# A graph attention layer on one core: the second norm's transposes ahead of the scores on TensorE, the second split of the gelu output ahead of the probabilities' copies on VectorE

## The chip, the cores and the metric

One Trainium2 chip, one of its cores. The metric is device time in microseconds of one execution. Durations inside an execution come from the profile of one execution.

## The reference

64 graphs of 128 nodes with 256 features go through one pre-norm transformer layer whose attention is masked and biased by the graph's 0/1 adjacency. All is float32.

```python
nx = _ln(x, ln1_g, ln1_b)
q, k, v = nx @ wq + bq, nx @ wk + bk, nx @ wv + bv           # 8 heads of 32
bias = jnp.where(adj > 0, 0.1 * adj * adj, -jnp.inf)
scores = einsum('bhqd,bhkd->bhqk', q, k) / np.sqrt(HD) + bias
attn = jax.nn.softmax(scores, axis=-1)
x1 = x + (einsum('bhqk,bhkd->bhqd', attn, v) merged @ wo + bo)
n2 = _ln(x1, ln2_g, ln2_b)
return x1 + jax.nn.gelu(n2 @ w1 + b1, approximate=False) @ w2 + b2   # 256 -> 1024 -> 256
```

## The kernel before

The graphs are taken two at a time (GG = 2), which makes 32 pairs. A pair is called g in the code and counts in steps of UNIT = 8, since semaphores count eight to a pair. Every matmul with a weight matrix is done as three fp32r matmuls of 256 columns: both operands are split into a high part (rounded to fp32r) and a low part (what is left), and `split_product` (L155) and `split_product_rows` (L160) issue low times high, high times low and high times high.

Each engine has its instructions written out by hand, first a `prologue()` and then slots. A **slot** works on several pairs at once. In the slot of pair g, TensorE computes the scores of g, weighs the values of g-1 (`before`), does the second norm's transposes and the gelu MLP's up projection of g-2 (`two_ago`) and the down projection of g-3 (`three_ago`). It also projects q, k and v of g+1 (`ahead`) and transposes the first norm of g+2. The slots run from 4 to 34. Slots 4 to 27 are a loop (L173) whose body holds two slots, so that the even slots are one copy of the code and the odd slots the other. The rest are written out.

The order on TensorE in a slot (L418) is: scores (L343, 16 matmuls over 32 rows of the array), weighing the values (L364, 16 matmuls over 32 of its columns), n2_transpose (L383, four transposes into bank 0 of `step`), down 1 and 2, project k and q, project out, project v, down 3, up 0, 1 and 2, four groups of probability transposes (L357), nx_transpose (L321), up 3, down 0. The fp32 matmuls of scores and weighing stand twice in the profile (x32).

Four rules hold the slot's beginning and end together. The scores write the `att` banks, and the copies of the transposed probabilities (probT_out, L801 to L804, on VectorE) read them, so scores(g) waits on `d_probT` for all copies of g-1. `n2_transpose` writes bank 0 of `step`, out of which gelu 3 of g-3 reads, so it waits on `a_h`; its input n2 is written by ln2_apply (L828), which signals `d_n2`. The gelu output `h` has two buffers of two chunks: gelu cc (L632, ScalarE) waits on `d_hlo` until VectorE has split chunk pair cc-2. Splitting is h_high (L834, a cast, 128x512) and h_low (L838, a subtraction, recorded as L741).

The order on VectorE at a slot's end (L916 to L930) is: y_out, h_high and h_low of pair of chunks 0, the four probT_out, h_high and h_low of pair 1, ln2_apply; the next slot begins with nxT_low, h_high and h_low of pair 2 and the scores' maxima (L783). GpSimd scales the probabilities (L263) once VectorE has inverted their sums (L799), computes the second norm's rstd (L244, L246), adds the output bias to the residual (L250), adds b2 to x1 (L256) and computes the first norm's rstd (L238, L240).

Of the kernel before, what the change touches and what calls it, by code (L numbers as in the profile page):

```python
# [29 lines left out]
def gnn_layer(nc, x, adj, vec_cols, vec_rows, wq, wk, wv, wo, w1, w2, out):  # L30
# [15 lines left out]
    with ExitStack() as ctx:  # L46
# [3 lines left out]
        def sem(name):  # L50
            return ctx.enter_context(nc.semaphore(name))
# [92 lines left out]
        s_up, a_h, d_hhi, d_hlo, s_down, d_y = (sem("s_up"), sem("a_h"), sem("d_hhi"), sem("d_hlo"),  # L144
                                                sem("s_down"), sem("d_y"))
# [166 lines left out]
        def _(pe):  # L312
# [16 lines left out]
            def project_qk(g, w, bank):  # L329
                for c in range(DC):  # L330
                    for k in range(DC):
                        mm = split_product(step[:, bank, c * T:(c + 1) * T], w, c * P, (c + 1) * P,
                                           nxT_hi[:, k, :], nxT_lo[:, k, :], k, k == 0, k == DC - 1)
                mm.then_inc(s_qk, HALF)
# [8 lines left out]
            def scores(g):  # L343

                pe.wait_ge(a_qk, g + UNIT)
                wait(pe, d_probT, g)
                for j in range(GG):
                    for hh in range(NH):
                        r0 = (hh % HC) * HD
                        c0 = j * D + (hh // HC) * P  # L350
                        mm = nc.tensor.matmul(att[:, hh % HC, c0:c0 + P],  # L351
                                              qT[r0:r0 + HD, hh // HC, j * P:(j + 1) * P],
                                              kT[r0:r0 + HD, hh // HC, j * P:(j + 1) * P], start=True, stop=True,
                                              tile_position=(r0, 0))
                mm.then_inc(s_score, UNIT)
# [8 lines left out]
            def weigh_values(g, par):  # L364
                pe.wait_ge(d_v, g + UNIT)
                for j in range(GG):
                    pe.wait_ge(d_probT, g + HALF * (j + 1))
                    for hh in range(NH):
                        p0 = (hh % HC) * HD
                        c0 = j * D + (hh // HC) * P  # L370
                        mm = nc.tensor.matmul(mix[p0:p0 + HD, c0:c0 + P], v[par][:, j, hh * HD:(hh + 1) * HD],  # L371
                                              probT[:, j, hh, :], start=True, stop=True, tile_position=(0, p0))
                mm.then_inc(s_oT, UNIT)
# [9 lines left out]
            def n2_transpose(g):  # L383
                pe.wait_ge(d_n2, g + UNIT)
                for k in range(DC):
                    for j in range(GG):
                        mm = nc.tensor.transpose(step[:, 0, k * T + j * P:k * T + (j + 1) * P],  # L387
                                                 n2[:, j, k * P:(k + 1) * P], ident[:, :])
                mm.then_inc(s_n2T, UNIT)
# [27 lines left out]

            def slot(g, par, has):  # L418
                before, ahead, two_ago, three_ago = g - UNIT, g + UNIT, g - 2 * UNIT, g - 3 * UNIT
                if has(0):  # L420
                    scores(g)
                if has(-1):
                    if has(-3):

                        pe.wait_ge(a_h, three_ago + 6)
                    else:
                        pe.wait_ge(d_x1, before)
                    weigh_values(before, 1 - par)
                if has(-2):
                    if has(-3):  # L430
                        pe.wait_ge(a_h, three_ago + 8)
                    n2_transpose(two_ago)
                if has(-3):
                    mlp_down(three_ago, 1)
                    mlp_down(three_ago, 2)
                if has(1):
                    pe.wait_ge(d_nxT, ahead + UNIT)
                    project_qk(ahead, "wk", 1)
                    if has(-2):
                        pe.wait_ge(d_n2T, two_ago + UNIT)  # L440
                    project_qk(ahead, "wq", 0)
                if has(-1):
                    project_out(before)
                if has(1):
                    if has(0):
                        pe.wait_ge(d_score, g + UNIT)
                    project_v(ahead, att[:, 0, :])
                if has(-3):
                    mlp_down(three_ago, 3)
                if has(-2):  # L450
                    if has(1):
                        pe.wait_ge(a_qk, ahead + UNIT)
                    else:
                        pe.wait_ge(d_n2T, two_ago + UNIT)
                    mlp_up(two_ago, 0, step[:, 0, :])
                    mlp_up(two_ago, 1, step[:, 1, :])
                    if has(-1):
                        pe.wait_ge(d_x1, g)
                    mlp_up(two_ago, 2, mix[:, :])
                if has(0):  # L460
                    pe.wait_ge(d_v, (ahead if has(1) else g) + UNIT)
                    prob_transpose(g, 0, 0)
                    prob_transpose(g, 0, 1)
                    prob_transpose(g, 1, 0)
                    prob_transpose(g, 1, 1)
                if has(2):
                    if has(-2):
                        pe.wait_ge(a_h, two_ago + 4)
                    elif has(1):
                        pe.wait_ge(a_qk, ahead + HALF)  # L470
                    nx_transpose(g + 2 * UNIT)
                if has(-2):
                    pe.wait_ge(a_h, two_ago + 2)
                    mlp_up(two_ago, 3, step[:, 0, :])
                    wait(pe, d_y, two_ago)
                    mlp_down(two_ago, 0)
# [262 lines left out]
        def _(dve):  # L739
# [94 lines left out]
            def h_high(g, cc):  # L834
                dve.wait_ge(a_h, g + 2 * cc + 2)
                dve.tensor_copy(h_hi[:, 2 * cc:2 * cc + 2, :], h[:, cc % 2, :, :]).then_inc(d_hhi, 2)  # L836

            def h_low(g, cc):  # L838
                dve.wait_ge(d_hhi, g + 2 * cc + 2)
                low(h_lo[:, 2 * cc:2 * cc + 2, :], h[:, cc % 2, :, :], h_hi[:, 2 * cc:2 * cc + 2, :]).then_inc(d_hlo, 2)  # L840
# [38 lines left out]
            def slot(g, par, has):  # L879
                before, ahead, two_ago, three_ago = g - UNIT, g + UNIT, g - 2 * UNIT, g - 3 * UNIT  # L880
                if has(1):
                    nxT_low(ahead)
                if has(-3):
                    h_high(three_ago, 2)
                    h_low(three_ago, 2)
                if has(0):
                    score_max(g, 0)
                    score_max(g, 1)
                if has(-1):
                    oT_low(before)  # L890
                if has(-2):
                    n2T_low(two_ago)
                if has(0):
                    score_max(g, 2)
                if has(-3):
                    h_high(three_ago, 3)
                    h_low(three_ago, 3)
                if has(0):
                    score_max(g, 3)
                if has(2):  # L900
                    ln1_apply(g + 2 * UNIT, par)
                if has(1):
                    edges(ahead)
                if has(0):
                    sums_inverse(g, 0)
                if has(3):
                    ln1_stats(g + 3 * UNIT, 1 - par)
                if has(1):
                    v_out(ahead, 1 - par, att[:, 0, :])
                if has(-1):  # L910
                    residual(before, 1 - par)
                if has(0):
                    sums_inverse(g, 1)
                if has(-1):
                    ln2_stats(before)
                if has(-3):  # L916
                    y_out(three_ago, 1 - par)
                if has(-2):
                    h_high(two_ago, 0)
                    h_low(two_ago, 0)  # L920
                if has(0):
                    probT_out(g, 0, 0)
                    probT_out(g, 0, 1)
                    probT_out(g, 1, 0)
                    probT_out(g, 1, 1)
                if has(-2):
                    h_high(two_ago, 1)
                    h_low(two_ago, 1)
                if has(-1):
                    ln2_apply(before)  # L930

# [112 lines left out]

            prologue()
            pipeline(dve, slot)


# [30 lines left out]
```

## Time and profile before

| what | value |
|---|---|
| median of 3 runs | 727.77 us (727.77 to 728.48) |
| the profiled execution | 728.57 us |
| its span, first to last instruction | 726.7 us |
| mean granted TensorE clock | 0.998 |
| TensorE matmul busy | 717.3 us, 99% |
| TensorE weight load busy | 700.9 us, 96% |
| VectorE busy | 604.4 us, 83% |
| ScalarE busy | 487.8 us, 67% |
| GpSimd busy | 283.6 us, 39% |

The names in the rows: PE is TensorE's matmuls, PEld its weight loads, DVE is VectorE, ACT ScalarE, POOL GpSimd. "L351" is a line of the kernel. A row `DVE L741 TENSOR_TENSOR h_lo<-h,h_hi` is the subtraction h_low. `x_b` is the tile x1_b2, `n` is n2. In a timeline row the number in front is the start, the next the time from the first start to the last end of the instructions merged in the row, and what stands in brackets is how long the engine sat idle before it and what ended that.

### The profile page before, as it was taken

How to read it: one execution, taken by the hardware profiler on the slowest of the kernel's cores; microseconds unless marked ns; L12 is line 12 of the kernel's file. 1: busy time of each engine (PE TensorE's matmuls, PEld its weight loads, DVE VectorE, ACT ScalarE, POOL GpSimd, SP SyncE). 2: the span in 40 equal slices, each digit the busy share in tenths (PEclk: the TensorE clock that was granted, in tenths of full speed). 3: DMA queues.
4: the chain of work that ended last, by engine and by line, in shares of the span. 5: the costliest groups of instructions: out<-in, count | busy, mean ns of one | idle time of the engine just before them, and what ended most of it. 6: DMA issues, size and time to landing. Idle time of an engine off the chain costs nothing.

```text
span 726.7 us, 22087 instructions
## 1 busy us (share of the span) xinstructions
PE 717.3 (99%) x7500; PEld 700.9 (96%) x7500; DVE 604.4 (83%) x2161; ACT 487.8 (67%) x1575; POOL 283.6 (39%) x328
## 2 busy tenths in 40 slices
PE   9899999999999999999999999999999999999998
PEld 8789999999999999999999999999999999999997
DVE  4899888888787988878888787988878888777874
ACT  3687757776576776667776576775667676667731
POOL 1354444324444233444324444233443324443310
PEclk9999999999999999999999999999999999999999
DMA  9101111101111111111101111010111101111000
GB/s 288 40 23 38 53 52 52 37 24 41 51 51 51 35 37 29 51 51 51 35 19 47 51 51 51 27 45 29 51 51 51 29 22 51 37 38 31 18 15 30
DMA packets 37539, 33.23 MB, mean 46 GB/s; under 512 B 2304, under 2 KB 37120, under 8 KB 37504
## 3 DMA queue, kind: packets, MB, share of 16 engines
q1 hardware_dynamic: 36416, 31.74, 14.1%
q10 hardware_dynamic: 1088, 1.05, 0.4%
q8 instruction: 19, 0.31, 0.2%
q14 instruction: 16, 0.13, 0.1%
HBM read 24.39 MB, written 8.39 MB: 45 GB/s over the span
## 4 chain that ended last, share of the span: by engine, by line
PE 94%; DVE 2%; DMA 1%; SPq 1%; issue 1%; POOL 0%; ACT 0%; DVEq 0%; POOLq 0%; ACTq 0%
PE step L157 30%; PE mlp L162 25%; PE att L360 7%; PE mix L162 6%; PE mix L157 6%; PE att L162 6%; PE att L351 5%; PE mix L371 4%; PE step L387 3%; PE step L325 2%; DMA x_in<-in_x_dram 1%; SPq L188 1%; DVE sneg L792 1%; POOL prob L263 0%; PE mlp L411 0%
## 5 line engine op out<-in xcount | busy, mean ns | idle before, releaser
L263 POOL TENSOR_TENSOR prob<-prob,rinv 128x512 f32<-128x512 f32 x128 | 130.5, 1040 | 374.9 <-DVE rinv L799 374.9
L645 ACT ACTIVATE prob<-sneg,mneg 128x128 f32<-128x128 f32 x512 | 198.3, 391 | 4.6 <-DVE mneg L792 3.1
L162 PE MATMUL mlp<-w_lo,h_hi 128*128 128x256 f32 x512 | 146.3, 286 | 0.0
L162 PE MATMUL mlp<-w_hi,h_hi 128*128 128x256 f32 x512 | 143.8, 281 | 0.0
L162 PE MATMUL mlp<-w_hi,h_lo 128*128 128x256 f32 x512 | 143.8, 281 | 0.0
L637 ACT ACTIVATE h<-step,bias_col 128x256 f32<-128x256 f32 x192 | 78.9, 473 | 81.9 <-DVE h_lo L741 45.1
L792 DVE CUSTOM_DVE_ANT_0 sneg<-att,edge_bias 128x128 f32<-128x128 f32 x512 | 114.8, 287 | 0.3 <-issue 0.2
L741 DVE TENSOR_TENSOR h_lo<-h,h_hi 128x512 fp32r<-128x512 f32 x128 | 99.3, 776 | 12.8
L157 PE MATMUL step<-n2T_hi,w_lo 128*128 128x256 f32 x384 | 109.8, 286 | 0.0
L157 PE MATMUL step<-n2T_lo,w_hi 128*128 128x256 f32 x384 | 107.3, 279 | 0.0
L157 PE MATMUL step<-n2T_hi,w_hi 128*128 128x256 f32 x384 | 107.1, 279 | 0.0
L645 ACT ACTIVATION_READ_ACCUMULATOR prob<-sneg,mneg 128x1 f32 x512 | 96.9, 189 | 0.0
L162 PEld LDWEIGHTS mlp<-w_lo,h_hi 128*128 128x128 f32 x512 | 96.7, 189 | 0.0
L162 PEld LDWEIGHTS mlp<-w_hi,h_lo 128*128 128x128 f32 x512 | 96.6, 189 | 0.0
L162 PEld LDWEIGHTS mlp<-w_hi,h_hi 128*128 128x128 f32 x512 | 96.4, 188 | 0.0
L803 DVE COPY probT<-att 128x512 f32<-128x512 f32 x128 | 79.8, 680 | 17.8 <-PE att L360 17.7
L836 DVE CAST h_hi<-h 128x512 fp32r<-128x512 f32 x128 | 61.4, 481 | 31.9 <-ACT h L637 31.8
L157 PEld LDWEIGHTS step<-n2T_lo,w_hi 128*128 128x128 f32 x384 | 72.4, 188 | 0.0
L157 PEld LDWEIGHTS step<-n2T_hi,w_lo 128*128 128x128 f32 x384 | 72.2, 188 | 0.1
L157 PEld LDWEIGHTS step<-n2T_hi,w_hi 128*128 128x128 f32 x384 | 72.2, 188 | 0.0
L614 ACT CAST nxT_hi<-step 128x512 fp32r<-128x512 f32 x32 | 18.8, 587 | 73.1 <-PE step L325 73.1
L637 ACT ACT_TABLE_LOAD x30 | 38.5, 1283 | 37.7 <-PE step L157 37.4
(115 smaller groups left out, 1917.6 us busy)
## 6 DMA issues: line engine op xcount, KB each, us to landing
x_in<-in_x_dram SPq DMA_DIRECT2D x32, 256.0 KB, 2.6
x_res<-in_x_dram SPq DMA_DIRECT2D x32, 256.0 KB, 2.6
out_dram<-y SPq DMA_DIRECT2D x32, 256.0 KB, 2.1
adj_in<-in_adj_dram SPq DMA_DIRECT2D x32, 128.0 KB, 2.4
w_raw<-in_L_gnn_w_dram SPq DMA_DIRECT2D x2, 1024.0 KB, 11.3
wq_raw<-in_L_gnn_wq_dram ACTq DMA_DIRECT2D x1, 256.0 KB, 3.9
wk_raw<-in_L_gnn_wk_dram ACTq DMA_DIRECT2D x1, 256.0 KB, 4.1
wv_raw<-in_L_gnn_wv_dram ACTq DMA_DIRECT2D x1, 256.0 KB, 5.9
```

The costliest lines, as they stand in the source:

```text
L157: mm = nc.tensor.matmul(psum, l[:, k, n_from:n_to], r, start=first and t == 0, stop=last and t == 2)
L162: mm = nc.tensor.matmul(psum, l, r[:, k, :], start=first and t == 0, stop=last and t == 2, skip_group_check=skip)
L263: pool.tensor_tensor(prob[:, j, heads, :], prob[:, j, heads, :], rinv[:, j, heads].unsqueeze(2).to_broadcast([P, 4, P]), ALU.mult).then_in ...
L351: mm = nc.tensor.matmul(att[:, hh % HC, c0:c0 + P], qT[r0:r0 + HD, hh // HC, j * P:(j + 1) * P], kT[r0:r0 + HD, hh // HC, j * P:(j + 1) * ...
L360: mm = nc.tensor.transpose(att[:, 2 * j + half, i * P:(i + 1) * P], prob[:, j, 4 * half + i, :], ident[:, :])
L371: mm = nc.tensor.matmul(mix[p0:p0 + HD, c0:c0 + P], v[par][:, j, hh * HD:(hh + 1) * HD], probT[:, j, hh, :], start=True, stop=True, tile_p ...
L637: act.activation(h[:, cc % 2, i, :], bank[:, i * T:(i + 1) * T], ACT.Gelu, bias=bias_col[:, 3 * DC + c:3 * DC + c + 1]).then_inc(a_h, 1)
L645: e = act.activation(prob[:, j, hh, :], sneg[:, j, hh, :], ACT.Exp, bias=mneg[:, j, hh:hh + 1], scale=-1.0, accum_out=lsum[:, j, hh:hh + 1])
L741: return dve.tensor_tensor(out_, full, high.bitcast(F32), ALU.subtract)
L792: i = dve.tensor_tensor_reduce(out=sneg[:, j, hh, :], in0=att[:, hh % HC, c0:c0 + P], in1=edge_bias[:, j, :], scale=-1.0, scalar=3e38, op0 ...
L803: dve.tensor_copy(probT[:, j, 4 * half:4 * half + 4, :], att[:, 2 * j + half, :].rearrange("p (h q) -> p h q", h=4)).then_inc(d_probT, QUA ...
L836: dve.tensor_copy(h_hi[:, 2 * cc:2 * cc + 2, :], h[:, cc % 2, :, :]).then_inc(d_hhi, 2)
```

## The change

On TensorE, `n2_transpose(two_ago)` with its wait on `a_h` moves from behind the weighing of the values to the very front of the slot. On VectorE, h_high and h_low of pair 1 move from behind the four probT_out to in front of them. The first part of the diff is TensorE's `slot`, the last is VectorE's. Both are in `slot`, so they hold for slots 4 to 34; the prologues are as they were.

```diff
             def slot(g, par, has):
                 before, ahead, two_ago, three_ago = g - UNIT, g + UNIT, g - 2 * UNIT, g - 3 * UNIT
+                if has(-2):
+                    if has(-3):
+                        pe.wait_ge(a_h, three_ago + 8)
+                    n2_transpose(two_ago)
                 if has(0):
                     scores(g)
                 if has(-1):
...
                     weigh_values(before, 1 - par)
-                if has(-2):
-                    if has(-3):
-                        pe.wait_ge(a_h, three_ago + 8)
-                    n2_transpose(two_ago)
...
                 if has(-2):
                     h_high(two_ago, 0)
                     h_low(two_ago, 0)
+                if has(-2):
+                    h_high(two_ago, 1)
+                    h_low(two_ago, 1)
                 if has(0):
                     probT_out(g, 0, 0)
                     probT_out(g, 0, 1)
                     probT_out(g, 1, 0)
                     probT_out(g, 1, 1)
-                if has(-2):
-                    h_high(two_ago, 1)
-                    h_low(two_ago, 1)
                 if has(-1):
                     ln2_apply(before)
```

TensorE at the start of the loop's even slot, as a difference (the rows with a minus are of before, those with a plus of the change; L387 is the transposes of n2, L351 the scores, L371 the weighing of the values, and the REGISTER_ALU rows compute the values of the waits):

```order
+L384 REGISTER_ALU
+L387 MATMUL step<-ident,n 128x128 x4
+L345 REGISTER_ALU
 L351 MATMUL att<-kT,qT 128x128 x16
-L425 REGISTER_ALU
+L429 REGISTER_ALU
 L367 REGISTER_ALU
 L371 MATMUL mix<-probT,v 32x128 x16
-L431 REGISTER_ALU
-L384 REGISTER_ALU
-L387 MATMUL step<-ident,n 128x128 x4
 L400 REGISTER_ALU
```

The four transposes and their wait went past the scores and the weighing, and the down projection (L400) now follows the weighing directly.

VectorE at the end of the loop's even slot before (L836 and L741 split the gelu output, L803 copies the transposed probabilities out of PSUM, L831 is ln2_apply):

```order
L836 CAST h_hi<-h 128x512
L741 TENSOR_TENSOR h_lo<-h,h_hi 128x512
L802 REGISTER_ALU
L803 COPY probT<-att 128x512 x2
L802 REGISTER_ALU
L803 COPY probT<-att 128x512 x2
L835 REGISTER_ALU
L836 CAST h_hi<-h 128x512
L741 TENSOR_TENSOR h_lo<-h,h_hi 128x512
L831 TENSOR_SCALAR n<-x,mv,rs 128x256 x2
```

The same place in the changed kernel:

```order
L836 CAST h_hi<-h 128x512
L741 TENSOR_TENSOR h_lo<-h,h_hi 128x512
L835 REGISTER_ALU
L836 CAST h_hi<-h 128x512
L741 TENSOR_TENSOR h_lo<-h,h_hi 128x512
L802 REGISTER_ALU
L803 COPY probT<-att 128x512 x2
L802 REGISTER_ALU
L803 COPY probT<-att 128x512 x2
L831 TENSOR_SCALAR n<-x,mv,rs 128x256 x2
```

The four copies now have one cast and one subtraction more in front of them; ln2_apply and all behind it have as much in front of them as before.

## Rows read from the trace of the kernel before

**Rows 1.** Windows: odd slot 15; busy us per engine, PEclk, DMA share, GB/s
```profile
326.55:348.40 21.85, 21.85 (x236) 21.40 (x235) 19.57 (x72) 16.02 (x51) 8.88 (x10) 1.00 0.14 42
```

**Rows 2.** Waits: who waited for whom, us in total, times, longest
```profile
ACT h L637 <- DVE h_lo L741: 45.8, 31, 3.6
ACT L637 <- PE step L157: 37.4, 12, 3.1
...
PEld step L387 <- issue: 5.8, 29, 0.2
```

**Rows 3.** Timeline of PE, end of even slot 14, start of slot 15
```profile
326.33 0.28 PE L162 MATMUL mlp<-w_hi,h_hi 128*128 128x256 f32 x1
326.55 1.17 PE L351 MATMUL att<-kT,qT 32*128 32x128 f32 x32
327.65 1.08 PE L371 MATMUL mix<-probT,v 128*32 128x128 f32 x32
328.66 0.66 PE L387 MATMUL step<-ident,n 128*128 128x128 f32 x4
329.07 0.36 PE L162 MATMUL mlp<-w_lo,h_hi 128*128 128x256 f32 x1
329.27 0.28 PE L162 MATMUL mlp<-w_hi,h_lo 128*128 128x256 f32 x1
```

**Rows 4.** Timeline of DVE, end of even slot 14
```profile
321.24 0.95 DVE L836 CAST h_hi<-h 128x512 fp32r<-128x512 f32 x1 [1.94 <-ACT h L637]
322.29 1.58 DVE L741 TENSOR_TENSOR h_lo<-h,h_hi 128x512 fp32r<-128x512 f32 x1
323.79 2.47 DVE L803 COPY probT<-att 128x512 f32<-128x512 f32 x4
326.18 0.41 DVE L836 CAST h_hi<-h 128x512 fp32r<-128x512 f32 x1
...
327.31 0.73 DVE L831 TENSOR_SCALAR n<-x,mv,rs 128x256 f32<-128x256 f32 x2
```

**Rows 5.** Timeline of PE, prologue: scores behind transposes; 256 columns behind the weighing
```profile
16.86 0.60 PE L325 MATMUL step<-ident,nx 128*128 128x128 f32 x4
17.39 1.17 PE L351 MATMUL att<-kT,qT 32*128 32x128 f32 x32
...
49.51 1.08 PE L371 MATMUL mix<-probT,v 128*32 128x128 f32 x32
...
50.52 0.39 PE L157 MATMUL step<-nxT_hi,wq_lo 128*128 128x256 f32 x1
50.76 0.28 PE L157 MATMUL step<-nxT_lo,wq_hi 128*128 128x256 f32 x1
```

**Rows 6.** Timeline, prologue: the scores that waited for a probability copy
```profile
45.56 0.69 DVE L803 COPY probT<-att 128x512 f32<-128x512 f32 x1 [0.23 <-PE att L360]
...
46.40 1.17 PE L351 MATMUL att<-kT,qT 32*128 32x128 f32 x32 [0.16 <-DVE probT L803]
```

**Rows 7.** Timeline of DVE and PE, start of slot 4
```profile
86.16 0.74 DVE L831 TENSOR_SCALAR n<-x,mv,rs 128x256 f32<-128x256 f32 x2 [0.60 <-POOL rs L246]
...
86.31 1.17 PE L351 MATMUL att<-kT,qT 32*128 32x128 f32 x32
```

**Rows 8.** Timeline of POOL, slot 14, and POOL beside DVE, slot 13
```profile
321.85 1.47 POOL L256 TENSOR_TENSOR x_b<-x,rows_in 128x512 f32<-128x512 f32 x1
...
324.06 0.70 POOL L240 TENSOR_TENSOR rs<-ve,mhalf 128x2 f32<-128x2 f32 x1
...
302.52 0.70 POOL L240 TENSOR_TENSOR rs<-ve,mhalf 128x2 f32<-128x2 f32 x1
...
302.70 0.42 DVE L836 CAST h_hi<-h 128x512 fp32r<-128x512 f32 x1
```

**Rows 9.** Timeline of ACT and DVE, end of odd slot 15
```profile
342.07 0.84 ACT L637 ACTIVATE h<-step,bias_col 128x256 f32<-128x256 f32 x2 [0.56 <-PE step L157]
...
343.98 2.48 DVE L803 COPY probT<-att 128x512 f32<-128x512 f32 x4 [1.10 <-PE att L360]
```

## The prediction

> **What bounds the kernel now.** I read the windows first. In a slot of the loop TensorE is busy for all of its 21.85 us at a granted clock of 1.00, its full level of 2.4 GHz [rows 1]. VectorE is busy for 19.57 us there, ScalarE for 16.02 and GpSimd for 8.88. So a slot lasts as long as TensorE's own work, and an edit can save time only by making that work shorter. It can cost time wherever it puts a wait in front of TensorE. The waits come second. ScalarE waits 45.8 us in all for the subtraction h_low [rows 2], but that wait ends on an engine that is off the path, so taking it away is worth nothing by itself. It matters only in that n2_transpose needs gelu 3, which needs h_low of pair 1. Last comes the timeline of a slot's end, since the scores stand at the seam: they need all four probability copies of VectorE. The reader is to see there how close the two are, and that even and odd slots differ.
>
> In the even slot the copies begin at 323.79 and the last ends at 323.79 + 2.47 = 326.26 [rows 4]; the scores begin at 326.55 [rows 3]. They are not held up: they start 0.22 behind the last matmul's start at 326.33. But VectorE has no idle time left ahead of the copies. The first cast and the subtraction take 0.95 and 1.58 us and end at 323.87, and the copies follow with no idle time, held by nothing but VectorE's own queue. In the odd slot VectorE sits idle for 1.10 us before the copies [rows 9]. The difference comes from the even slot's table load for gelu, which waits for TensorE (12 times, one for each even slot of the loop [rows 2]), so that gelu 0 and the first split come later and meet GpSimd's x_b (321.85 to 323.32 [rows 8]).
>
> **The change part by part.**
>
> VectorE, even slots. One cast and one subtraction go in front of the copies. They occupy VectorE from 326.18 to 327.31, 1.13 us [rows 4]. Nothing is idle there to hide them, so the copies end at 326.26 + 1.13 = 327.39. From a last copy's end to the scores that wait for it the prologue shows 46.40 - (45.56 + 0.69) = 0.15 us [rows 6], so the scores can't start before 327.54.
>
> TensorE at the same seam. The transposes now stand in front. They can follow the last matmul by its usual 0.12, at 326.45. In the prologue scores follow the start of four transposes by 17.39 - 16.86 = 0.53 [rows 5], so TensorE is ready for the scores at 326.98. It waits until 327.54: **0.56 us in each of 12 even slots, 6.7 us**. Nothing covers it, since everything on TensorE is queued behind the scores, and all other engines follow TensorE.
>
> It does not grow or heal. In the next slot ln2_apply and all that follows on VectorE have as much ahead of them as before, so VectorE is no later. At the end of the even slot VectorE waits 1.94 us for gelu 0 [rows 4], which waits for TensorE, so that the same meeting recurs relative to TensorE.
>
> The transposes' own wait. Gelu 3 can now start once h_low of pair 1 has ended at about 323.79 + 1.2 = 325.0 and TensorE's up 3 has ended; with its 0.84 us for the pair of activations it is through by about 326.1, ahead of 326.45. That wait costs nothing. Without the VectorE half of the change it would cost, since h_low then ends at 327.4. So the two edits belong together.
>
> VectorE, odd slots. The pair takes 1.13 us and 1.10 were idle [rows 9]. Gelu 1 ends at 342.91, so the pair can start at 343.0. If the pair meets GpSimd, the cast may be held by a whole x_b (1.47 plus its last 0.3, 1.8 us) and the subtraction may take the even slot's 1.5 (322.29 to 323.79): 3.3 us, which ends the copies at 348.8 and frees the scores at about 348.9. Undisturbed it is 344.1 plus 2.5 plus 0.15. The scores would be ready at 348.40 + 0.43 = 348.83. I take no wait, and 0.1 per slot as the upper end.
>
> The switches of shape on TensorE, all 28 slots with scores (4 to 31). Before: from the last matmul of down 0 (326.33) to the second of down 1 (329.27) 2.94 us [rows 3]. After: 0.12, 0.53, then scores and weighing 328.66 - 326.55 = 2.11 [rows 3], then first to second matmul behind a weighing, 50.76 - 50.52 = 0.24 [rows 5]: 3.00. The weighing itself hands over to a matmul of 256 columns after 50.52 - 49.51 = 1.01, as it does to the transposes. So +0.06 us per slot, **1.7 us**. The lower end: weight loads sat idle 0.20 us in front of the transposes, 29 times [rows 2]; were that gone, the slot would gain 0.14. The upper end: the transposes of n2 are 0.08 slower than those of the prologue, as their 329.07 - 328.66 = 0.41 against 0.33 for the three steps between four, and so +0.14. Times 28: -3.9 to +3.9. The scores leave the 128-row shape and the weighing enters it again, as before. The Trainium skill says (TensorEngine Tiling (Array Packing), section Key Properties) that changing the tiling mode drains TensorE. The slot has three such changes either way, so by that rule alone this term would be zero and the sum 1.7 us lower; the 0.53 behind transposes in [rows 5] is why I keep it.
>
> Slot 4. ln2_apply of pair 2 ends at 86.16 + 0.74 = 86.90 [rows 7], and the transposes can't start before some 87.05. They would be ready at 86.31 - 0.10 = 86.21. Once only: **0.8 us**.
>
> Moved waits. Behind the transposes' `a_h` wait stand the scores, and behind them the softmax. The first maxima and exponentials start later by the wait, but VectorE and ScalarE reach them late anyway: VectorE by its own queue, ScalarE by the weighing that it copies first. No DMA is moved or passed, and SyncE's and GpSimd's queues are as before.
>
> **Sum.** 6.7 + 1.7 + 0.8 = 9.2 us on the profiled execution's 728.57, 737.8. That execution stands 0.8 above the median of the runs, so the median after should be **737.0 us**, 1.3% slower.
>
> **The rivals.** What this kernel's measurement can tell from no change is 0.2%, 1.5 us.
>
> Rival 1, the meeting with GpSimd dissolves. If x_b and the first subtraction of the even slot miss each other, the subtraction takes its usual 0.69 in place of 1.58, 0.89 earlier, more than the 0.56 of the wait. The sum is then 1.7 + 0.8: 730.3. For it: the meeting is a matter of tenths. Against: GpSimd's queue is released by VectorE, which is released by TensorE just before, so both keep their distance.
>
> Rival 2, which ends **faster**: the switch of shape gets cheaper. Its place is the slot's start, its price -0.14 us per slot, the 0.20 us idle of the weight loads [rows 2] being saved. As long as the wait for the copies stands it can't decide: that would take (6.7 + 0.8)/28 = 0.27 per slot. Where the wait is under 0.13 us per even slot it does: 728.57 - 3.9 + 0.8, less 0.8, 724.7. For it: nothing in the rows beyond the idle time itself.
>
> Rival 3, GpSimd's small instructions hold the moved pair. Its rstd L240 runs from 324.06 to 324.76 [rows 8], just where the moved subtraction would begin (324.3). If that had to wait it would end 0.45 later, 12 x 0.45 = 5.4 more: 742.4. Against: in slot 13 the same instruction ran from 302.52 to 303.22, and the cast that began inside it at 302.70 took its usual 0.42 [rows 8]. The skill's rule speaks for this rival: in the Trainium skill (SBUF — State Buffer, section SBUF: two separate sides) GpSimd and VectorE take a shared port pair as an exclusive lock for a whole instruction, and the loser fully blocks. By that rule, the trace agrees for the stretched 1.58 us beside x_b but not for the cast at 302.70.
>
> Rival 4, the odd slots wait too, as VectorE is held twice by GpSimd. The price is 0.1 us where only the bounds above meet; if the copies came as late as in the even slots, 12 x 0.56 = 6.7, 743.7. For it: the pair starts just where GpSimd's two long additions run. Against: 1.10 us idle.
>
> That the edit doesn't do what it says is out: both instructions move in both copies of the loop's body.
>
> **How the numbers follow.** Forecast 0.63, with a range of its own of 733 to 741 (the switches' ends, and the wait between 0.4 and 0.7). Rival 1 0.13, rival 2 0.04, rival 3 0.08, rival 4 0.08, and 0.04 for none of these making a difference. The range goes from 730.0 to 742.5: it takes in the forecast and rivals 1 and 3 and leaves out rivals 2 and 4. Faster by over 0.2% is rival 2, 0.04. Within 0.2% are the last case and the lower part of rival 1, 0.10. Slower is the rest, 0.86.
>
> **What would show it.** In the changed kernel the transposes L387 should have no wait beyond slot 4, where they wait some 0.8 us for ln2_apply. The scores L351 should sit idle for the copies L803, some 0.5 us 12 times, in even slots only, and the list of waits should hold them with about 6 us in all. ScalarE's wait for h_low should be nearly gone. The two-slot period should be about 44.4 in place of 43.70. The forecast is wrong if the scores never wait, if the odd slots wait as long as the even ones, or if TensorE without waits takes other than some 21.9 us per slot.

## The result and the profile after

The changed kernel takes 765.66 us (median of 6 runs, 765.05 to 766.06), the kernel before 728.56 us beside it. The ratio is 1.0513, 95% interval 1.0502 to 1.0524: 37.1 us or 5.1% slower. The forecast was 737.0 us with a range of 730.0 to 742.5. The sign was right, the size was off by more than a factor of four, and the time lies far outside the range.

The list of waits of the changed kernel shows at once who is late (columns as in [rows 2]):

```profile
PE step L387 <- DVE n L831: 29.8, 29, 1.6
...
PEld step L387 <- issue: 25.9, 18, 1.8
...
DVE sneg L792 <- PE att L351: 10.0, 28, 1.0
...
PEld mlp L162 <- issue: 5.7, 29, 0.2
PEld att L351 <- issue: 4.9, 29, 0.2
...
ACT h L637 <- DVE h_lo L741: 3.1, 3, 1.3
```

The transposes L387 wait for ln2_apply (L831) 29 times, 29.8 us in all. The forecast had that wait once, for 0.8 us, in slot 4. The wait of the scores L351 for the copies L803, which it had 12 times, is nowhere in the loop: the first of the signs that the forecast gave for being wrong. ScalarE's wait for h_low fell from 45.8 to 3.1 us, as foretold, and no slot got shorter by it. VectorE now stands for the scores (L792, the maxima) 28 times, 10.0 us in all.

Windows from the scores of slot 14 to those of 15 and on to those of 16 (each edge 0.07 us behind the scores' start), which answer to [rows 1]:

```profile
318.67:342.35 23.68, 22.10 (x237) 21.43 (x236) 19.57 (x68) 15.00 (x49) 8.90 (x10) 1.00 0.12 39
342.35:365.07 22.72, 22.13 (x237) 21.44 (x236) 19.82 (x68) 15.11 (x49) 9.13 (x10) 1.00 0.14 40
```

An even slot takes 23.68 us and an odd one 22.72, where every slot took 21.84 on average. The granted clock is 1.00 in both. From scores to scores the loop's 12 pairs of slots grew by 2.72 us each, 32.6 us. From slot 28's scores to the end it is 763.3 - 643.43 = 119.9 us against 726.7 - 610.46 = 116.2, 3.6 us more, and up to slot 4's scores 0.3. That is the 36.6 us between the two spans.

The timeline of the seam behind even slot 14, TensorE, which answers to [rows 3]:

```profile
339.86 0.28 PE L162 MATMUL mlp<-w_hi,h_hi 128*128 128x256 f32 x1
341.72 0.63 PE L387 MATMUL step<-ident,n 128*128 128x128 f32 x4 [1.58 <-DVE n L831]
```

VectorE there, which answers to [rows 4]:

```profile
334.78 0.94 DVE L836 CAST h_hi<-h 128x512 fp32r<-128x512 f32 x1 [1.95 <-ACT h L637]
335.83 1.57 DVE L741 TENSOR_TENSOR h_lo<-h,h_hi 128x512 fp32r<-128x512 f32 x1
337.32 0.42 DVE L836 CAST h_hi<-h 128x512 fp32r<-128x512 f32 x1
337.85 0.69 DVE L741 TENSOR_TENSOR h_lo<-h,h_hi 128x512 fp32r<-128x512 f32 x1
338.45 2.48 DVE L803 COPY probT<-att 128x512 f32<-128x512 f32 x4
340.85 0.73 DVE L831 TENSOR_SCALAR n<-x,mv,rs 128x256 f32<-128x256 f32 x2
```

The reader is to see three things. The copies end at 340.93, and ln2_apply, which is behind them, at 341.58; the transposes start 0.14 later. Counted from the last matmul's start, TensorE was ready at 339.98 (339.86 + 0.12), so it stood 1.74 us. And the scores no longer see the copies, because the transposes in front of them wait for something later still.

The seam behind odd slot 13, VectorE and GpSimd, which answers to [rows 8, 9]:

```profile
311.12 0.69 DVE L741 TENSOR_TENSOR h_lo<-h,h_hi 128x512 fp32r<-128x512 f32 x1
311.99 1.25 DVE L836 CAST h_hi<-h 128x512 fp32r<-128x512 f32 x1 [0.18 <-ACT h L637]
313.34 1.58 DVE L741 TENSOR_TENSOR h_lo<-h,h_hi 128x512 fp32r<-128x512 f32 x1
314.85 2.47 DVE L803 COPY probT<-att 128x512 f32<-128x512 f32 x4
317.24 0.72 DVE L831 TENSOR_SCALAR n<-x,mv,rs 128x256 f32<-128x256 f32 x2
...
311.53 1.42 POOL L250 TENSOR_TENSOR x_res<-x_res,bo_row 128x512 f32<-128x512 f32 x1
312.92 1.46 POOL L256 TENSOR_TENSOR x_b<-x,rows_in 128x512 f32<-128x512 f32 x1
```

TensorE there:

```profile
317.15 0.28 PE L162 MATMUL mlp<-w_hi,h_hi 128*128 128x256 f32 x1
318.02 0.66 PE L387 MATMUL step<-ident,n 128*128 128x128 f32 x4 [0.58 <-DVE n L831]
```

The moved pair now falls on GpSimd's two additions. Its cast takes 1.25 us and its subtraction 1.58, in place of 0.42 and 0.69. From the cast's start to the first copy's it is 2.86 us, where the pair alone takes 1.13. So in odd slots too ln2_apply comes too late, at 317.96, and the transposes start at 318.02, 0.75 behind 317.27 (317.15 + 0.12).

### The profile page after: what moved, and what is told of

It reads as the page before. It is cut to its first block, busy times and chain, and to the rows that moved or that the text cites. A ratio compares the mean times of both kernels' runs of the same rounds, so it can differ in the third digit from the quotient of the medians.

```text
span 763.3 us, 22087 instructions
## 1 busy us (share of the span) xinstructions
PE 725.2 (95%) x7500; PEld 702.0 (92%) x7500; DVE 632.3 (83%) x2161; ACT 484.7 (64%) x1575; POOL 288.8 (38%) x328
## 4 chain that ended last, share of the span: by engine, by line
PE 82%; DVE 10%; ACT 4%; issue 3%; POOL 1%; ACTq 0%; DVEq 0%; POOLq 0%
PE step L157 25%; PE mlp L162 19%; PE att L360 7%; PE mix L162 6%; PE mix L157 6%; PE att L162 5%; DVE probT L803 5%; PE att L351 4%; PE mix L371 4%; PE step L387 3%; ACT h L637 2%; DVE n L831 2%; PE step L325 2%; DVE sneg L792 1%; ACT prob L645 1%
## 5 line engine op out<-in xcount | busy, mean ns | idle before, releaser
L792 DVE CUSTOM_DVE_ANT_0 sneg<-att,edge_bias 128x128 f32<-128x128 f32 x512 | 114.9, 286 | 10.4 <-PE att L351 10.0
L741 DVE TENSOR_TENSOR h_lo<-h,h_hi 128x512 fp32r<-128x512 f32 x128 | 112.4, 878 | 13.2 <-DVE h_hi L836 0.5
L836 DVE CAST h_hi<-h 128x512 fp32r<-128x512 f32 x128 | 72.6, 568 | 38.3 <-ACT h L637 38.2
L645 ACT ACTIVATION_READ_ACCUMULATOR prob<-sneg,mneg 128x1 f32 x512 | 99.4, 194 | 0.0
L803 DVE COPY probT<-att 128x512 f32<-128x512 f32 x128 | 79.5, 678 | 0.9 <-PE att L360 0.8
L651 ACT CAST oT_hi<-mix 128x512 fp32r<-128x512 f32 x32 | 18.8, 588 | 89.7 <-PE mix L371 89.7
```

The source lines that it names most:

```text
L645: e = act.activation(prob[:, j, hh, :], sneg[:, j, hh, :], ACT.Exp, bias=mneg[:, j, hh:hh + 1], scale=-1.0, accum_out=lsum[:, j, hh:hh + 1])
L741: return dve.tensor_tensor(out_, full, high.bitcast(F32), ALU.subtract)
L792: i = dve.tensor_tensor_reduce(out=sneg[:, j, hh, :], in0=att[:, hh % HC, c0:c0 + P], in1=edge_bias[:, j, :], scale=-1.0, scalar=3e38, op0 ...
L803: dve.tensor_copy(probT[:, j, 4 * half:4 * half + 4, :], att[:, 2 * j + half, :].rearrange("p (h q) -> p h q", h=4)).then_inc(d_probT, QUA ...
```

## The experiments

Two theories were set against each other. **Theory L**: TensorE's transposes at the slot's front wait for ln2_apply in every slot, since VectorE does it last in the slot before. **Theory C**, the forecast's: only the scores' wait for the copies costs. Each kernel was run beside the kernel before. "Even" and "odd" are the slots of the loop, from scores to scores in the profile.

The ratio is to the kernel before on the same chip; the slots are the usual values of the loop, good to about 0.02 us.

| kernel | us | ratio (95% interval) | even, odd slot us |
|---|---|---|---|
| before | 728.56 | 1 | 21.84, 21.84 |
| the change | 765.66 | 1.0513 (1.0502 to 1.0524) | 23.68, 22.72 |
| TensorE's half | 768.09 | 1.0535 (1.0513 to 1.0558) | 23.90, 23.84 |
| the same once more | 765.48 | 1.0523 (1.0495 to 1.0552) | 23.89, 22.28 |
| VectorE's half | 742.04 | 1.0195 (1.0178 to 1.0213) | 22.84, 21.95 |
| ln2_apply early | 753.62 | 1.0364 (1.0346 to 1.0383) | 23.06, 22.18 |
| ln2_apply early, GpSimd held | 729.76 | 1.0026 (1.0013 to 1.0038) | 21.88, 21.87 |
| the same, pair behind the copies | 747.91 | 1.0278 (1.0262 to 1.0293) | 22.58, 22.28 |
| the change, GpSimd held | 737.73 | 1.0132 (1.0116 to 1.0147) | 22.45, 21.90 |
| before, GpSimd held | 730.95 | 1.0040 (1.0027 to 1.0054) | 21.84, 21.84 |
| transposes behind the scores | 748.46 | 1.0279 (1.0264 to 1.0295) | 23.05, 22.15 |
| ln2_apply one place later | 783.95 | 1.0778 (1.0760 to 1.0796) | 24.27, 23.32 |

**TensorE's half alone.** n2_transpose first, VectorE as before.

```diff
+                if has(-2):
+                    if has(-3):
+                        pe.wait_ge(a_h, three_ago + 8)
+                    n2_transpose(two_ago)
                 if has(0):
                     scores(g)
...
-                if has(-2):
-                    if has(-3):
-                        pe.wait_ge(a_h, three_ago + 8)
-                    n2_transpose(two_ago)
```

> TensorE's half of the change alone: the transposes of n2 at the slot's front, VectorE as before. Theory L (the transposes wait for ln2_apply, which VectorE does last in a slot, and not only in slot 4): VectorE's order is as before, so ln2_apply still ends 1.7 us after TensorE is ready in even slots and about 0.1 after it in odd ones, and gelu 3 ends 1.9 and 0.2 after it, so a wait of about 2.0 in 12 even slots, 0.3 in 12 odd ones, 0.3 to 0.5 in the four behind the loop, and 0.1 per slot for the changes of shape: 24 + 4 + 1.5 + 3 = 32, about 760 us. Theory C (the forecast's: only the scores' wait for the probability copies costs): the copies end as before, no wait, 729 to 732 us.

Measured 768.09 us; theory C's 729 to 732 is out, and theory L's 760 is 8 us too low (5.5 by the second measurement below). The wait is there, but here gelu 3 ends it, as it ends even later than ln2_apply. The profiled execution had a span of 777.0 us, since all but one of its odd slots took 23.7 to 23.8 us. What was different in them is told in the last section. The same kernel once more:

> TensorE's half alone, once more, for a profile in which the granted clock stays at 1.00. Theory L: even slots 23.9 us and odd ones 22.3, against 23.68 and 22.72 of the whole change; about 765 us. In the profile of the first run the odd slots took 23.84, with a granted clock of 0.62 behind the wait; if that belongs to the kernel and not to that run, it will be there again.

765.48 us, and 10 of the 12 odd slots now take 22.28. The wait in the whole profile, and the seam behind even slot 14:

```profile
PE step L387 <- ACT h L637: 24.8, 23, 1.8
...
340.04 0.66 PE L387 MATMUL step<-ident,n 128*128 128x128 f32 x4 [1.77 <-ACT h L637]
340.63 1.17 PE L351 MATMUL att<-kT,qT 32*128 32x128 f32 x32
```

So TensorE's half costs by itself what the whole change costs. VectorE's half takes the wait for gelu 3 away and uncovers ln2_apply 0.2 us before it in even slots (23.68 us against 23.89), and makes odd slots 0.4 longer.

**VectorE's half alone.**

```diff
                 if has(-2):
                     h_high(two_ago, 0)
                     h_low(two_ago, 0)
+                if has(-2):
+                    h_high(two_ago, 1)
+                    h_low(two_ago, 1)
                 if has(0):
                     probT_out(g, 0, 0)
```

> VectorE's half alone: the pair of splits ahead of the copies, TensorE as before. Both theories: the transposes stand 2.1 us behind the scores and find n2 done. The scores wait for the copies: these end at 327.39 in place of 326.26 and the scores can start 0.15 later, 327.54 in place of 326.55, 1.0 us in 12 even slots, none in odd ones: 12 us, about 740.5. If VectorE's order is of no matter to the scores: 728.6.

742.04 us. Its waits:

```profile
PE att L351 <- DVE probT L803: 11.8, 14, 0.9
```

Even slots grew by 1.00 us, as worked out. Odd slots grew by 0.11, which was not expected, 1.3 us over the loop; no run shows why. The mechanism of the forecast is real, with the price it was given. In the whole change it is hidden behind the transposes' wait.

**ln2_apply early.** The change, with ln2_apply ahead of the first split in even slots and between the two splits in odd ones.

```diff
+                if has(-1) and par == 0:
+                    ln2_apply(before)
                 if has(-2):
                     h_high(two_ago, 0)
                     h_low(two_ago, 0)
+                if has(-1) and par == 1:
+                    ln2_apply(before)
                 if has(-2):
                     h_high(two_ago, 1)
                     h_low(two_ago, 1)
...
-                if has(-1):
-                    ln2_apply(before)
```

> The change, and ln2_apply taken out of its last place: in even slots ahead of the first split (where VectorE sat idle for 1.9 us), in odd slots between the first and the second split. Theory L: the transposes no longer wait, and what is left is what the forecast described, the scores waiting for the copies: 0.5 to 0.6 us in 12 even slots (7), 0.3 to 1.2 in 12 odd ones (4 to 14) because the pair and ln2_apply there meet GpSimd, and 0.1 per slot of shape changes (3): 742 to 752 us. If the transposes' wait for ln2_apply is not the cause: about 766 as the change itself.

753.62 us, a little above the upper end. The transposes start nearly on time (beyond slot 4 TensorE waits 2.0 us for gelu 3 in all, in two places), and the scores wait for the copies, 28 times:

```profile
PE att L351 <- DVE probT L803: 15.3, 28, 0.9
```

What was not foreseen is the price of ln2_apply where it now stands. It runs beside GpSimd's additions:

```profile
328.43 2.65 DVE L831 TENSOR_SCALAR n<-x,mv,rs 128x256 f32<-128x256 f32 x2 [1.39 <-POOL rs L246]
```

Its two instructions take 2.65 us in place of 0.73, so even slots lost 1.2 us and not 0.6.

**ln2_apply early and GpSimd held.** The same, and GpSimd's additions wait for the second split.

```diff
+                if has(-2):
+                    pool.wait_ge(d_hlo, g - 2 * UNIT + 4)
                 if has(0):
                     add_bo(g, par)
                 if has(-1):
                     add_b2(before, 1 - par)
```

> As the kernel with ln2_apply early, and GpSimd's two long additions wait until the second split is done, so that they run beside the copies out of PSUM. Theory L with VectorE and GpSimd contending for SBUF: the casts and subtractions take 0.42 and 0.69 us everywhere (no 1.58), the copies are through before TensorE is ready, no wait at all; what is left is the changes of shape on TensorE, 0.1 us in 28 slots: 731 to 733 us. If the stretched subtractions have another cause than GpSimd's additions, the same time as the kernel with ln2_apply early alone.

729.76 us, a little under the expected 731 to 733. (The two added lines make L387 into L389, L351 into L353, L831 into L833.) The seam behind odd slot 13, TensorE without a wait:

```profile
304.90 0.60 PE L389 MATMUL step<-ident,n 128*128 128x128 f32 x4
305.43 1.17 PE L353 MATMUL att<-kT,qT 32*128 32x128 f32 x32
```

VectorE in the even slot that follows:

```profile
321.02 0.74 DVE L833 TENSOR_SCALAR n<-x,mv,rs 128x256 f32<-128x256 f32 x2 [1.40 <-POOL rs L246]
321.68 0.43 DVE L838 CAST h_hi<-h 128x512 fp32r<-128x512 f32 x1
322.21 0.69 DVE L743 TENSOR_TENSOR h_lo<-h,h_hi 128x512 fp32r<-128x512 f32 x1
322.81 0.42 DVE L838 CAST h_hi<-h 128x512 fp32r<-128x512 f32 x1
323.34 0.69 DVE L743 TENSOR_TENSOR h_lo<-h,h_hi 128x512 fp32r<-128x512 f32 x1
```

Each of these has its short time again, and TensorE's order of the change costs 0.03 us a slot (21.875 against 21.84), where 0.1 was expected. Without waits the change's order on TensorE is next to free, and gains nothing.

**The pair behind the copies again**, all else as in the last kernel.

```diff
-                if has(-2):
-                    h_high(two_ago, 1)
-                    h_low(two_ago, 1)
                 if has(0):
                     probT_out(g, 0, 0)
                     probT_out(g, 0, 1)
                     probT_out(g, 1, 0)
                     probT_out(g, 1, 1)
+                if has(-2):
+                    h_high(two_ago, 1)
+                    h_low(two_ago, 1)
```

> As the kernel with ln2_apply early and GpSimd's additions late, but the second pair of splits stands behind the copies again, as before the change. Theory L with a second cause behind the first (gelu 3 frees the bank that the transposes write, and gelu 3 waits for h_low of pair 1): the transposes now wait for ScalarE, 0.9 to 1.0 us in even slots and 0.2 to 0.3 in odd ones, 12 x 1.25 = 15 more than with the pair ahead of the copies: 744 to 746 us. If ln2_apply is the only thing that the transposes can wait for: 730.

747.91 us, 2 us over the expectation, with its mechanism: the transposes wait for ScalarE. Against the last kernel even slots grew by 0.70 us and odd ones by 0.41, less uneven than the 0.95 and 0.25 expected. So behind ln2_apply a second condition stands ready, and the 729.76 us need VectorE's half of the change too.

**The change, GpSimd held**, and **before, GpSimd held**: the diff of GpSimd above on the one and on the other.

> The change as it is, ln2_apply in its last place, with GpSimd's two long additions held until the second split is done. If GpSimd's additions are what pushes VectorE's queue past the slot's end, taking them away is enough: in even slots the first subtraction ends 0.9 earlier and ln2_apply at about 0.1 before TensorE is ready; in odd ones 0.7 to 1.5 earlier: waits of at most 0.1 to 0.2 us, 730 to 733 us. If the place of ln2_apply behind four copies costs by itself: 12 x (1.7 + 0.7) less what GpSimd took, 740 to 750.

737.73 us, above the 730 to 733 of the one theory and under the 740 of the other. Odd slots are back at 21.90. Even slots keep 0.6 us. Their seam:

```profile
331.15 0.63 PE L389 MATMUL step<-ident,n 128*128 128x128 f32 x4 [0.39 <-DVE n L833]
```

ln2_apply, at 330.08, took 0.93 us there beside x_b, and ended just too late.

> The kernel before with GpSimd's additions held in the same way. TensorE never waits in the loop before, so this changes nothing: 727.7 to 728.6, within 0.2% of before. A difference would say that GpSimd's place matters to TensorE in some way of its own.

730.95 us, 0.4% slower, which was not expected. The loop is unchanged (21.84). The time lies behind it: from the last scores to the end 728.6 - 675.02 = 53.6 us against 726.7 - 675.53 = 51.2. There TensorE waits for h_low once, 0.9 us, for oT_low once, 0.4, and for ln2_apply once, 0.3, and the kernel before has none of these waits there. So the held additions go with up to 2.4 us behind the loop in that kernel, and the times of the kernels with GpSimd held are compared by their slots as well.

**The transposes between scores and weighing**, VectorE as changed.

```diff
                 if has(0):
                     scores(g)
+                if has(-2):
+                    if has(-3):
+                        pe.wait_ge(a_h, three_ago + 8)
+                    n2_transpose(two_ago)
                 if has(-1):
...
                     weigh_values(before, 1 - par)
-                if has(-2):
-                    if has(-3):
-                        pe.wait_ge(a_h, three_ago + 8)
-                    n2_transpose(two_ago)
```

> VectorE as changed, and on TensorE the transposes stand between the scores and the weighing. The scores wait for the copies as with VectorE's half alone (0.9 to 1.0 us in even slots), and the transposes, 1.1 us behind them, find n2 done in both kinds of slots (VectorE's ln2_apply ends 0.65 behind the copies): 742 us as with VectorE's half alone, plus the changes of shape, which are four a slot here and not three. If each change costs what the idle time in front of the transposes shows (0.1 to 0.2 us): 28 x 0.15 = 4, 746. If the transposes wait here too, 750 or more.

748.46 us, 2.5 over the expected 746. The wait of the scores is that of VectorE's half (11.7 us), and the slots are 0.20 to 0.21 us longer than there. This order changes the array's shape four times a slot and not three. The seam behind even slot 14, TensorE:

```profile
335.04 1.17 PE L351 MATMUL att<-kT,qT 32*128 32x128 f32 x32 [0.92 <-DVE probT L803]
336.14 0.66 PE L387 MATMUL step<-ident,n 128*128 128x128 f32 x4
336.73 1.08 PE L371 MATMUL mix<-probT,v 128*32 128x128 f32 x32
...
337.96 0.28 PE L162 MATMUL mlp<-w_hi,h_lo 128*128 128x256 f32 x1
```

The same place with VectorE's half alone:

```profile
333.71 1.17 PE L351 MATMUL att<-kT,qT 32*128 32x128 f32 x32 [0.92 <-DVE probT L803]
...
335.83 0.66 PE L387 MATMUL step<-ident,n 128*128 128x128 f32 x4
336.24 0.36 PE L162 MATMUL mlp<-w_lo,h_hi 128*128 128x256 f32 x1
336.44 0.28 PE L162 MATMUL mlp<-w_hi,h_lo 128*128 128x256 f32 x1
```

From the scores' start to the second matmul of the down projection it is 2.92 us here and 2.73 there. The difference stands right behind the transposes: 0.59 us from their start to the weighing, with its other shape, and 0.41 to the down projection, which keeps theirs. I read it as the price of the fourth change. The idle time in front of weight loads doesn't price it: the changed kernel, with three changes, has two such rows of 0.2 us, 29 times, as well (in front of the scores and of the down projection).

The Trainium skill says (TensorEngine Tiling (Array Packing), section Key Properties) that changing the tiling mode drains TensorE. If the cost goes with the number of such drains, both runs agree: 0.03 us where the number of changes stayed at three, 0.2 where it rose to four.

**ln2_apply one place later**, behind nxT_low of the next slot. The prologue's last ln2_apply goes, as slot 4 now does it.

```diff
                 if has(1):
                     nxT_low(ahead)
+                if has(-2):
+                    ln2_apply(two_ago)
...
-                if has(-1):
-                    ln2_apply(before)
```

> The change with ln2_apply one place later on VectorE: behind nxT_low, the first work of the next slot (VectorE does no more and no less). Theory L (the transposes start 0.14 us behind ln2_apply in every slot): nxT_low takes 0.60 of VectorE's queue, so each slot of the loop grows by 0.6, from 23.68 and 22.72 to about 24.3 and 23.3, and with it 28 x 0.6 = 17 us in all: 782 us, more if the granted clock falls behind the longer waits. If something else sets the transposes' start: within 2 us of the change's 765.7.

783.95 us, 2 over the expectation. Even and odd slots both grew by 0.60 us, from 23.68 to 24.27 and from 22.72 to 23.32: one place on VectorE, one for one on TensorE. That settles theory L.

## Why the prediction was wrong

**What bounds the kernel** was read rightly: TensorE had no wait to lose, so but for the changes of shape the change could only cost, and it cost by a new wait on TensorE.

**The step that failed** is "Slot 4 ... Once only: 0.8 us". The row was read rightly, ln2_apply ends at 86.90 and TensorE is ready at 86.2 [rows 7], but I took it for a matter of the prologue, and put the transposes' wait for ln2_apply at nothing in all later slots. It came in all of them but the last: 1.58 us behind the loop's even slots and 0.59 behind its odd ones by the brackets of the rows, 29.8 us in all. It is the rule of every slot, since n2_transpose takes pair g-2, and ln2_apply in a slot takes g-1, so what the transposes need was made at the very end of the slot before. The working had the numbers for it: the same rows that gave the copies' end as 327.39 in the changed order put ln2_apply behind them, whose 0.73 us end at 328.04 in either order [rows 4], 0.14 before the start of the transposes; against 326.45 that is 1.7 us. The seam showed 1.74. "The transposes' own wait ... costs nothing" looked at one of their two semaphores, `a_h`, and not at `d_n2` inside the helper. So the "Sum" lacks its largest term.

**The scores' wait for the copies**, 0.56 us in 12 even slots, 6.7 us: right as a mechanism, but zero in the change, since a wait in front of the scores runs longer. The copies' end at 340.93 would have let the scores go at 341.08, and the transposes in front of them start only at 341.72. Alone it measured 1.00 us per even slot, which is the forecast's 327.54 less 326.55.

**The odd slots.** Taken as no wait, with rival 4 at 0.08. In fact the pair met GpSimd for 2.86 us, near the 3.3 that the working gave as its upper end, and with ln2_apply behind the copies that made 0.75 us of wait; with GpSimd held the odd slots went back to 21.90. But it is the transposes that wait, not the scores, as rival 4 had it. The copies end at 317.32, which with the 0.15 of [rows 6] frees the scores at 317.47, and TensorE would have come to them at 317.27 + 0.53 = 317.80. So of rival 4 the cause came, VectorE held twice by GpSimd, and the wait that it named did not.

**The changes of shape**, +0.06 us per slot: measured +0.03 where nothing waits, 1 us in all and not 1.7. In the change itself the even slots hold 0.10 and the odd ones 0.13 us beyond the waits; the scores start 0.56 to 0.58 us behind the transposes there, not 0.53. The upper end of that term set 0.41, from the first transpose to the matmul behind the fourth, against 0.33, from the first transpose to the fourth; these are not the same stretch, and nothing else hangs on it.

**Moved waits.** "VectorE and ScalarE reach them late anyway" missed for VectorE, which stands 10.0 us for the scores now. By itself that costs nothing: with ln2_apply early and GpSimd held the same wait is 26.6 us, and the slots are within 0.03 us of before.

**Rival 1**, that the meeting with GpSimd dissolves, did not come by itself; made by hand it is the largest single lever of those tried on the changed kernel, from 765.66 to 737.73 us with no other edit. The early ln2_apply takes that on to 729.76. These shares hold in this order of the steps; the early ln2_apply alone gave 12 us and not 8. **Rival 2**, cheaper changes of shape, did not occur. **Rival 3**, that GpSimd's rstd holds the moved pair, did not either: in even slots the moved pair took 0.42 and 0.69 us with that rstd beside it.

**It does not grow or heal** held: even slots repeat to 0.02 us through the loop, and odd ones too but for the last, which is 0.06 longer.

No kernel tried is faster than before. The best with the changed order on TensorE is 0.26% slower.

## What to carry to other kernels

When an instruction is moved to the front of a repeated stage, list every semaphore that it waits for, in helpers too, and find for each the producer's place in the stage before. A wait seen at the first stage is the first of a series unless the row shows what makes it special. And the last work in a producer's queue sets the seam: ask what is last there before and after, not only what the change itself names.

A split or cast that is moved into an engine's idle time can take longer there than where it stood: look at what the neighbouring engine, here GpSimd, does in that gap.

## What the runs showed of the hardware

VectorE's instructions that read and write SBUF only were stretched while GpSimd added tiles of 128x512: 1.25 for 0.42 us (cast), 1.58 for 0.69 (subtraction), 2.65 for 0.73 (ln2_apply's two). The four copies out of PSUM kept their 2.48 us beside the same additions, in the change with GpSimd held (copies from 327.68, x_res from 327.99 to 329.28). The Trainium skill states for this (SBUF — State Buffer, section SBUF: two separate sides) an exclusive lock held for a whole instruction. The trace agrees for the long additions: the cast at 311.99 ended at 313.24, 0.29 us behind x_res's end at 312.95. It does not agree for the rstd instruction in [rows 8], which took 0.70 us from 302.52 and did not hold the cast that began at 302.70.

TensorE's granted clock can fall behind a wait. In the first profile of TensorE's half, windows of the engine's wait and of what followed it (columns as in [rows 1]):

```profile
345.30:347.70 2.40, 0.63 (x5) 0.42 (x4) 2.30 (x6) 1.41 (x3) 0.00 (x0) 1.00 0.00 0
347.70:350.00 2.30, 2.30 (x49) 1.98 (x51) 1.15 (x5) 0.71 (x1) 0.00 (x0) 0.62 0.00 0
348.50:351.50 3.00, 3.00 (x53) 2.29 (x46) 1.83 (x17) 0.10 (x1) 0.00 (x0) 0.50 0.00 0
350.00:353.00 3.00, 3.00 (x37) 2.57 (x30) 2.30 (x16) 1.60 (x5) 0.00 (x0) 0.72 0.00 0
```

And its scores there, whose 32 instructions took 1.66 us in place of 1.17:

```profile
347.16 0.66 PE L387 MATMUL step<-ident,n 128*128 128x128 f32 x4 [1.77 <-ACT h L637]
347.75 1.66 PE L351 MATMUL att<-kT,qT 32*128 32x128 f32 x32
```

TensorE had stood for 1.77 us. About 1 us after it went on, the granted clock fell to 0.50, its level of 1.2 GHz (1.00 is 2.4), and stayed there from 348.5 to 351.5, and the slot lost 1.56 us (23.84 against 22.28). All but one of this profile's odd slots in the loop lost 1.46 us or more. In the second profile of the same kernel 2 of the 12 did (23.80 and 23.77 us). The first of the two, behind a wait of 1.77 us:

```profile
480.50:483.50 3.00, 3.00 (x38) 2.52 (x38) 2.16 (x17) 1.07 (x3) 0.00 (x0) 0.50 0.00 0
```

In the profile of the change, with waits up to 1.59 us by the same column, the clock stood at 1.00 throughout the loop. In that of ln2_apply one place later, with waits up to 2.2 us, all but two slots repeat to a few hundredths. A wait on the bounding engine can so cost nearly twice its length, and not in every execution. What decides it stays open.
